# The order of two waits of TensorE at the start of each step of a recurrent layer

### Which function is being tuned?

```python
def cell(h, x):
    gi = x @ W_ih + b_ih
    gh = h @ W_hh + b_hh
    i_r, i_z, i_n = jnp.split(gi, 3, axis=-1)
    h_r, h_z, h_n = jnp.split(gh, 3, axis=-1)
    r = jax.nn.sigmoid(i_r + h_r)
    z = jax.nn.sigmoid(i_z + h_z)
    n = jnp.tanh(i_n + r * h_n)
    h_new = (1.0 - z) * n + z * h
    return (h_new, h_new)
...
x = x + _L0_cond_ref(x, cond_2048, ...)
x = x + _L1_cond_ref(cond_2048, x, ...)      # x is [16, 256, 512], h is [16, 512]
```

### What was edited?

At the start of each step, the wait for the turned state (`s_hc`) stands behind the wait for the seed (`s_sd`; in step 0 behind that for the loads of the weights, `s_lwh`) where it stood ahead of it. The values waited for are the same.

```diff
             for t in range(T):
                 for q, c in ((0, 0), (0, 1), (1, 0), (0, 2), (0, 3), (1, 1), (1, 2), (1, 3)):
                     if (q, c) == (0, 0):
-
-                        pe.wait_ge(s_hc, 2 * t if t else 1)
                         if t:
                             pe.wait_ge(s_sd, 2 * t - 1)
                         else:
                             pe.wait_ge(s_lwh, 128)
+                        pe.wait_ge(s_hc, 2 * t if t else 1)
                     elif (q, c) == (1, 0) and t:
                         pe.wait_ge(s_sd, 2 * t)
```

### Where does the old version spend its time?

The page is one execution under the profiler, slowest core; times in us unless marked ns, Lnnn a source line. Parts: engine busy times, 40 slices in busy tenths (PEclk is TensorE's granted clock), DMA queues, the critical chain, the costliest instruction groups (busy, mean ns, idle before and its releaser), DMA issues.

```text
span 3848.2 us, 68426 instructions
## 1 busy us (share of the span) xinstructions
PE 3811.2 (99%) x28841; PEld 2094.9 (54%) x28841; DVE 1130.5 (29%) x4016; ACT 1027.3 (27%) x3615; POOL 391.8 (10%) x481
## 2 busy tenths in 40 slices
PE   8999999999999999999999999999999999999997
PEld 5656656655656666645545545545545455455453
DVE  3322222222322233312322222222222222222223
ACT  3322322323322333312222222222222222222222
POOL 3111111111111122100000000000000000000000
DMA  2100000000000000221111111111111111111110
GB/s 102 44 17 15 14 11 17 17 17 14 14 17 17 17 17 12 67 48 36 36 36 36 36 36 38 34 35 36 38 36 34 36 38 35 36 34 41 30 33 14
DMA packets 130522, 119.37 MB, mean 31 GB/s; under 512 B 9932, under 2 KB 108440, under 8 KB 130216
## 3 DMA queue, kind: packets, MB, share of 16 engines
q1 hardware_dynamic: 130216, 115.00, 11.5%
HBM read 73.01 MB, written 41.94 MB: 30 GB/s over the span
## 4 chain that ended last, share of the span: by engine, by line
PE 99%; DVE 0%; issue 0%; DMA 0%; ACT 0%; POOL 0%; POOLq 0%; SPq 0%
PE ps L636 37%; PE ps L606 19%; PE ps L422 17%; PE ps L468 8%; PE ps L504 6%; PE ps L449 4%; PE ps L483 4%; PE ps L430 2%; PE ps L491 1%; PE ps L404 1%; PE ps L514 1%; DMA wemb<-in_L_cond_W_emb_dram 0%; PE ps L527 0%; PE ps L536 0%; ACT v L1081 0%
## 5 line engine op out<-in xcount | busy, mean ns | idle before, releaser
L636 PE MATMUL ps<-whh,hT 128*32 128x192 f32 x16384 | 1495.2, 564 | 16.4 <-DVE hT L894 16.4
L636 PEld LDWEIGHTS ps<-whh,hT 128*32 128x32 f32 x16384 | 792.5, 162 | 713.1 <-issue 261.4
L606 PE MATMUL ps<-wih,x1T 128*32 128x256 f32 x6144 | 781.3, 678 | 0.7 <-ACT x1T L990 0.7
L1081 ACT ACTIVATE v<-ps 128x128 f32<-128x128 f32 x512 | 142.2, 278 | 1483.8 <-PE ps L636 1483.8
L868 DVE SCALAR_TENSOR_TENSOR v<-v,ps 128x64 f32<-128x64 f32 x512 | 113.2, 221 | 1406.7 <-ACT v L1081 1406.7
L606 PEld LDWEIGHTS ps<-wih,x1T 128*32 128x32 f32 x6144 | 290.0, 159 | 361.3 <-issue 307.0
L422 PE MATMUL ps<-wqh,xh 128*128 128x512 f32 x384 | 331.2, 862 | 1.8 <-POOL xl L1128 1.8
L1198 POOL TENSOR_TENSOR outG<-hG,GI 128x128 f32<-128x128 f32 x256 | 116.5, 455 | 2112.1 <-DVE hG L887 2112.1
L422 PE MATMUL ps<-wqh,xl 128*128 128x512 f32 x384 | 317.3, 826 | 0.0
L468 PE MATMUL ps<-ident,P 128*128 128x128 f32 x1024 | 309.7, 509 | 0.0
L422 PE MATMUL ps<-wql,xh 128*128 128x512 f32 x384 | 300.7, 783 | 0.0
(11 more groups left out here) (94 smaller groups left out, 2731.1 us busy)
## 6 DMA issues: line engine op xcount, KB each, us to landing
gscr<-nat SPq DMA_DIRECT2D x96, 256.0 KB, 2.6
GI<-gscr SPq DMA_DIRECT2D x128, 192.0 KB, 3.6
xb<-in_x_dram SPq DMA_DIRECT2D x16, 512.0 KB, 3.6
xres<-in_x_dram SPq DMA_DIRECT2D x32, 256.0 KB, 2.8
xscr<-x1s SPq DMA_DIRECT2D x32, 256.0 KB, 2.0
x1n<-xscr SPq DMA_DIRECT2D x32, 256.0 KB, 2.6
GI<-xscr SPq DMA_DIRECT2D x128, 64.0 KB, 2.7
out_dram<-outG SPq DMA_DIRECT2D x128, 64.0 KB, 2.5
```

Of the source, the lines that this page charges most:

```text
L606: last = pe.matmul(F[G % 2][q, n], x1T[:, tt % 2, c, q], wih[:, c, g * D + 256 * half:g * D + 256 * half + 256], start=(c == 0), stop=(c = ...
L636: last = pe.matmul(ps[32 * j:32 * j + 32, q, 0:192], hT[:, 32 * c:32 * c + 32], whg[:, c, :, 128 * j + 64 * q:128 * j + 64 * q + 64], star ...
L1081: s.activation(v_rz[:, q, :], ps[:, q, 64:192], ACT.Tanh, scale=0.5).then_inc(s_tr, 1)
```

### How fast was the old version?

| | |
|---|---|
| median of 3 runs | 1767.65 us |
| lowest, highest | 1764.24 us, 3850.02 us |
| the profiled execution's own time | 3850.02 us |
| its span | 3848.2 us |
| TensorE matmul busy in it | 3811.2 us, 99% |
| VectorE, ScalarE, GpSimd busy | 1130.5, 1027.3, 391.8 us |
| L636 (state times whh) on the chain that ended last | 37% |
| L606 (input gates) on it | 19% |
| L894 to L636, idle time of TensorE | 16.4 us |

### Faster or slower?

The edit cost 0.94% of the run time.

| | before | after |
|---|---|---|
| median | 1765.95 us (4 runs) | 1780.14 us (4 runs) |
| lowest | 1762.75 us | 1778.99 us |
| ratio of after to before | | 1.0094, 95% interval 1.008 to 1.0107 |
| span of the profiled execution | 3848.2 us | 1780.4 us |

The change makes the kernel 0.94% slower, some 16.6 us. One of the four executions of before was disturbed (3850.02 us, the one whose rows stand ahead of the prediction, with state matmuls of 564 ns where they otherwise take 326 ns, for a cause that is not shown): the median of the table counts it in, which is why the two medians lie only 14.2 us apart, and the ratio leaves it out.

The account below looks back on a forecast made before the run. TensorE was taken to bound the changed place. Of at most 15 us most is hidden; perhaps 0.01 us a covered step and about 0.5 us from 15 uncovered steps sum to 1 to 4 us less: 1765 us, range 1753 to 1772.

Parts of the forecast that it names:

- Today the wait that ends last comes first, and behind it TensorE still has to pass a wait that is already met.: Start of each step: before the change, the met seed check follows the turned-state wait, costing at most 0.06 us.
- The seed is the earlier of the two.: Start of a step: the seed copy ends at 3006.95, the transpose at 3007.40; in the tail 3760.93 against 3761.38.
- A second check costs no more than 0.06 us a step, 15 us in all.: Transpose end to first state matmul: 0.06 us holds both waits, so over 255 steps at most 15 us, 0.9%.
- Most of it is hidden behind the input-gate matmuls, barely covered at the usual pace.: 240 steps with gate matmuls: little gained, perhaps 0.01 us a step if cover partly fails; 15 uncovered steps give about 0.5 us.
- the two terms: Usual pace: gate matmuls end some 1.4 us after they start, the state is turned after about 1.2 us.
- TensorE bounds the place.: Recurrence matmuls of L636: 1495.2 us of the 3848.2 us span, with only 16.4 us waited for the transposed state.
- The strongest way to the other side: a met check behind the late one, 1783 us.: If the seed is later at the fast clock, each step pays up to 0.06 us; slower by over 2%: chance 0.02.

### Why was the prediction wrong?

The prediction forecast 1 to 4 us less, 1765 us with a range of 1753 to 1772. Measured: 1780.14 us against 1765.95 us, ratio 1.0094 (1.008 to 1.0107), slower.

The main cause: the change makes TensorE wait for the turned state in an instruction of its own instead of on the weight load that reads it, and after the release it still has to pass the weight load. In ordinary executions the time from the end of the transpose to that weight load grows from 0.054 to 0.115 us (medians), the step from 3.89 to 3.97 us, and 225 of the 256 steps pay. The trace shows the wait instruction itself in this place: 51 ns in every step. A kernel in which nothing of the seed was left at this place, and the late wait stood alone, took 1781.55 us; the same kernel with the late wait riding took 1764.26 us. With the same waits and one more wait instruction the kernel took 1764.52 us when the late wait rode and 1808.46 us when it came first.

- *"Today the wait that ends last comes first, and behind it TensorE still has to pass a wait that is already met."* This is the step that failed. It took the order of the source for the order of the engine. In the built program the wait that is written first rides on the weight load and the one written second stands ahead of it. So before the change the late wait came last, and the change moved it to the front. This turned the direction of the forecast round. The Trainium skill, page Perfetto Trace Analysis, section Identifying Dependency Chains, says that an instruction waiting on several engines may get EventSemaphore instructions ahead of it for the further conditions. By that rule one of two waits becomes an instruction of its own, and the built program agrees; which of the two it is was seen only in the built program.
- *The seed is the earlier of the two.* Right: its copy ends 0.46 us ahead of the transpose in the changed kernel (1306.10 against 1306.56), 0.45 us in the disturbed profile.
- *A second check costs no more than 0.06 us a step, 15 us in all.* The size came close, but by luck: the 0.06 us were the handover with the late wait already in its cheap place, so they said nothing on what the dear place costs. An ordinary step grew by about 0.075 us, 0.06 of it in the handover, and one more met instruction behind the late wait brought the handover to 0.23 us.
- *Most of it is hidden behind the input-gate matmuls, barely covered at the usual pace.* For the kernel before this was right, and the two terms were good: the gate matmuls end 1.48 us after they start (forecast about 1.4), and the state is turned after 1.21 us (forecast about 1.2). The first four state matmuls start 0.216 us after the last four gate matmuls, as the gate matmuls do among themselves, so TensorE has no break. But the cover was weighed for a saving alone. A step without gate matmuls takes 3.886 us and one with them 3.895 us, so the cover is 0.01 us deep: it would have hidden a saving, and it could not hide a cost of 0.06 us. After the change the same gap is 0.29 us and the step 3.97 us, with gate matmuls or without. Only the 29 steps that also turn inputs have room, at 4.6 us in both kernels. The Trainium skill, page TensorE: Matmul & The Clock Gate, section Architectural detail: the array is 16× 32×32, not 1× 128×128, says that weight loads can be pulled ahead of matmuls in flight; the trace agrees, as the weight load of the kernel before starts at 1504.36 while the last gate matmuls are under way (1504.17 to 1504.57, the end modelled).
- *TensorE bounds the place.* Right for the steps with gate matmuls before the change, by 0.01 us a step, which the disturbed profile could not show: there a step took 8.4 us with gate matmuls and 6.8 us without. After the change it is no longer so: the loop of TensorE, ScalarE and VectorE sets the step, and whatever is added to the handover is paid in full.
- *The strongest way to the other side: a met check behind the late one, 1783 us.* The price was near and a wait did come to be passed behind the late one, but not for the reason given (a late seed in the usual execution): the seed stayed early, and the built order put the late wait first.

### What carries over to other kernels?

When an instruction needs two waits, look in the built program which one rides on it, and let it be the one that ends last; the other then costs nothing. The order of the source may be the reverse of the engine's. A cover that is just deep enough hides a saving and not a cost, so its depth has to be known for both signs: compare steps with and without the covering work, in an ordinary execution, and compare the starts of the matmuls on both sides of the handover. Here 97% busy was shown both by the kernel whose TensorE had no break (groups 0.216 us apart) and by the one that lost 0.08 us in every step.

### What did the runs show of the hardware that was not expected?

- A wait instruction whose conditions are met is free on TensorE ahead of the late wait (1764.52 us with one more of them, 1764.26 us with none), and dear behind it: one with two met conditions added 0.11 us to the handover (0.115 to 0.23 us) and 28 us to the kernel (1808.46 us against 1780.14 us). Of the 0.11 us it took 0.05 us itself, and 0.06 us passed before it started.
- The price of a late wait that stands alone depends on its form. Single, right ahead of the weight load, the step grew by about 0.075 us; as one of two conditions in one instruction at the same place, by 0.03 us. The records show the single one start 0.04 us after the release and take 0.05 us, and the pair begin long before the release and end 0.045 us behind it. What starts the pair early was not tried.
- After a late wait that stands alone the first groups of matmuls also start slightly slower: 1.92 us instead of 1.91 us from the first weight load to the next gate activation.
